# Expert layer 0: low parts of the input weights written tile by tile, and float32 input products for the last three ranks

## What was changed

The low parts of the two input matrices are written in the order tile, then column (`k m j`), so that the 128 columns of a tile lie side by side in `lows`; VectorE reads the words and their upper halves with a step of eight words for it. For ranks 5, 6 and 7 no low part of the input matrices is made: their gate and up products are one float32 matmul for each tile and half of D, in place of three bf16 ones, with the words of `raw` as the stationary operand (again every eighth) and with tokens whose high and low parts are summed in PSUM and copied as float32. The splits of six chunks on VectorE go from its order of steps.

```diff
+WHOLE_RANK = 5
...
+    def whole(self, i):
+
+        return self.FFN0 + 3 * WHOLE_RANK <= i < self.Q and (i - self.FFN0) % 3 != 2
...
     def low(self, eng, i):
         self.landed(eng, i)
+        if self.gathers(i) and (i - self.FFN0) % 3 != 2:
+            eng.tensor_tensor(self.lows[:, i % self.SLOTS, :].rearrange("p (k m j) -> p k m j", k=KD, m=HID0 // P),
+                              self.by_tile(self.raw[:, i % self.SLOTS, :]), self.by_tile(self.tops(i)), ALU.subtract).then_inc(self.s_lowv, 1)
+            return
...
+    def by_tile(self, t):
+
+        return t.rearrange("p (k j m) -> p k m j", k=KD, m=HID0 // P)
+
+    def low_tile(self, i, k, m):
+        return self.lows[:, i % self.SLOTS, k * HID0 + m * P:k * HID0 + (m + 1) * P]
...
+    def words(self, i):
+        return self.raw[:, i % self.SLOTS, :].rearrange("p (k c) -> p k c", k=KD)
...
     def part_of_dispatch(self, r, a, k):
+        if r >= WHOLE_RANK:
+            return self.S.ps[:, self.DB, k * RANK_CAPS[r]:(k + 1) * RANK_CAPS[r]]
...
-        for a in range(2):
-            for k in range(KD):
+        joined = r >= WHOLE_RANK
+        for k in range(KD):
+            for a in range(2):
                 for b in range(NT):
                     mm = pe.matmul(self.part_of_dispatch(r, a, k), self.zs[:, b, a, k:D:KD], self.place[:, b, self.slots(r)],
-                                   start=(b == 0), stop=(b == NT - 1))
+                                   start=(b == 0 and not (joined and a)), stop=(b == NT - 1 and not (joined and a == 0)))
...
+    def tokens_of(self, r):
+        tokens = self.ztr[:, r % 2, :]
+        return tokens.bitcast(F32) if r >= WHOLE_RANK else tokens
...
+    def in_weights(self, r, chunk, wp, k, m):
+        if r >= WHOLE_RANK:
+            return self.stream.words(chunk)[:, k, m:HID0:self.TILES]
+        return self.stream.low_tile(chunk, k, m) if wp == 1 else self.stream.part(chunk, 0, KD)[:, k, m:HID0:self.TILES]
...
-            for j, (wp, ap) in enumerate(PASSES):
+            passes = ((0, 0),) if r >= WHOLE_RANK else PASSES
+            for j, (wp, ap) in enumerate(passes):
...
-                        mm = pe.matmul(self.S.ps[:, bank, i * cap:(i + 1) * cap], self.stream.part(chunk, wp, KD)[:, k, m:HID0:self.TILES],
-                                       self.ztr[:, r % 2, at:at + cap], start=(i == 0 and j == 0 and k == 0),
-                                       stop=(j == 2 and k == KD - 1), skip_group_check=True)
+                        mm = pe.matmul(self.S.ps[:, bank, i * cap:(i + 1) * cap], self.in_weights(r, chunk, wp, k, m),
+                                       self.tokens_of(r)[:, at:at + cap], start=(i == 0 and j == 0 and k == 0),
+                                       stop=(j == len(passes) - 1 and k == KD - 1), skip_group_check=True)
...
-            steps = {1: 3, 2: 4, 4: 6, 5: 7, 6: 9, 7: 10, 11: 12, 12: 13, 14: 15, 15: 16, 16: 18, 17: 19, 18: 21, 19: 22}
+            steps = {1: 3, 2: 4, 4: 6, 5: 7, 6: 9, 7: 10, 11: 12, 12: 13}
```

More of the change, by code:

```diff
@@ L177, in on_vector @@
         if i < self.Q:
-            return (i - self.FFN0) % 3 != 2
+            return (i - self.FFN0) % 3 != 2 and not self.whole(i)
         return False
@@ L218, in low @@
                               ).then_inc(self.s_lowv if self.on_vector(i) else self.s_lowp, 1)
+    def words(self, i):
+        return self.raw[:, i % self.SLOTS, :].rearrange("p (k c) -> p k c", k=KD)
     def ready(self, eng, i):
         mine = self.on_vector(i)
-        eng.wait_ge(self.s_lowv if mine else self.s_lowp, (1 if mine else self.PIECES) * sum(self.on_vector(j) == mine for j in range(i + 1)))
+        eng.wait_ge(self.s_lowv if mine else self.s_lowp, (1 if mine else self.PIECES) * sum(self.on_vector(j) == mine and not self.whole(j) for j in range(i + 1)))
     def part(self, i, a, k, at=0, size=WIDTH):
@@ L1010, in dispatch @@
             pe.wait_ge(self.router.s_cwTs, 1)
-        for a in range(2):
-            for k in range(KD):
+        joined = r >= WHOLE_RANK
+        for k in range(KD):
+            for a in range(2):
                 for b in range(NT):
                     mm = pe.matmul(self.part_of_dispatch(r, a, k), self.zs[:, b, a, k:D:KD], self.place[:, b, self.slots(r)],
-                                   start=(b == 0), stop=(b == NT - 1))
+                                   start=(b == 0 and not (joined and a)), stop=(b == NT - 1 and not (joined and a == 0)))
         mm.then_inc(self.s_disp, 1)
+    def tokens_of(self, r):
+        tokens = self.ztr[:, r % 2, :]
+        return tokens.bitcast(F32) if r >= WHOLE_RANK else tokens
     def dispatched_high(self, act, r):
         act.wait_ge(self.s_disp, r + 1)
-        n = (2 if r < 3 else 4) * RANK_CAPS[r]
-        act.activation(self.ztr[:, r % 2, 0:n], self.S.ps[:, self.DB, 0:n], ACT.Copy).then_inc(self.s_za, 1)
+        n = (2 if r < 3 or r >= WHOLE_RANK else 4) * RANK_CAPS[r]
+        act.activation(self.tokens_of(r)[:, 0:n], self.S.ps[:, self.DB, 0:n], ACT.Copy).then_inc(self.s_za, 1)
     def dispatched_low(self, dve, r):
```

## The computation

```python
gate_logits = x @ Wg + bg
top_vals, top_idx = jax.lax.top_k(gate_logits, TOP_K)          # 2 of 8 experts
w = jax.nn.softmax(top_vals, axis=-1)
...
h = jnp.einsum('td,edh->eth', xf, W0) + b0[:, None, :]         # D 256 -> hidden 1024
g = jax.nn.silu(jnp.einsum('td,edh->eth', xf, W1) + b1[:, None, :])
y = jnp.einsum('eth,ehd->etd', h * g, W2) + b2[:, None, :]
out = jnp.einsum('te,etd->td', combine.reshape(n * s, NUM_EXPERTS), y)
```

## The kernel as it stood

| what | value |
|---|---|
| time, median of three runs | 310.05 us |
| time of the profiled execution | 308.04 us |
| its span on the slowest core | 306.0 us |
| PE (TensorE matmuls) busy | 264.0 us, 86% |
| PEld (its weight loads) busy | 211.3 us, 69% |
| DVE (VectorE) busy | 195.7 us, 64% |
| POOL (GpSimd) busy | 156.7 us, 51% |
| L1094 (input products), share of the chain that ended last | 17.4% |
| L217 on DVE (splits of 128x2048), 18 of them | 51.3 us |

### Its profile

How to read it: one execution, slowest core, us unless ns; L and a number is a source line. 1 busy time by engine, 2 the same in 40 slices (tenths; PEclk the granted TensorE clock), 3 DMA queues, 4 the chain that set the end, 5 groups by cost and what they waited for, 6 DMA issues and landing times.

```text
span 306.0 us, 6510 instructions; the slowest of 8 cores (298.2 to 306.0 us)
## 1 busy us (share of the span) xinstructions
PE 264.0 (86%) x2717; PEld 211.3 (69%) x2717; DVE 195.7 (64%) x384; ACT 116.9 (38%) x268; POOL 156.7 (51%) x171
## 2 busy tenths in 40 slices
PE   3898689597995999999989969889969479999992
PEld 2676544386894886789989937676737357888882
DVE  4598780869589266567998444886665872744442
ACT  2715030234252152344443344193133465653550
POOL 3364397199389363437997960133999940000000
PEclk9958959889798799999999999999989756999999
DMA  6993196096183066369868799900040000000001
GB/s 165 315 270 80 40 306 206 4 346 201 39 255 120 0 235 182 148 222 317 268 232 313 238 277 272 311 28 1 2 137 2 0 2 2 0 2 0 2 0 35
DMA packets 15122, 42.64 MB, mean 139 GB/s; under 512 B 1838, under 2 KB 8934, under 8 KB 11510
## 3 DMA queue, kind: packets, MB, share of 16 engines
q0 software_dynamic: 3456, 25.17, 25.2%
q1 hardware_dynamic: 11340, 16.93, 18.6%
q10 hardware_dynamic: 298, 0.14, 0.2%
HBM read 41.97 MB, written 0.26 MB: 138 GB/s over the span
## 4 chain that ended last, share of the span: by engine, by line
PE 69%; DVE 19%; issue 5%; ACT 5%; POOL 1%; DVEq 0%; POOLq 0%
PE banks L1094 17%; PE banks L1116 11%; PE banks L1246 7%; PE banks L1260 7%; PE banks L558 3%; PE banks L546 2%; DVE g_ws_lows L217 2%; PE banks L1814 2%; PE banks L1149 2%; PE banks L1530 2%; PE banks L1437 2%; PE banks L144 2%; DVE g_la_mx L1936 2%; DVE g_n_z L617 1%; DVE g_xa_pt L1618 1%
## 5 line engine op out<-in xcount | busy, mean ns | idle before, releaser
L217 POOL TENSOR_TENSOR g_ws_lows<-g_ws_raw 128x512 bf16<-128x512 f32 x80 | 87.1, 1123 | 11.2 <-DMA g_ws_raw<-in_L_xattn_Wkv 8.9
L195 POOL DMA_INDIRECT g_ws_raw<-in_L_ffn_W,g_ws_idx x24 | 33.1, 1378 | 48.9 <-PE banks L1094 27.5
L1094 PE MATMUL banks<-e_ztr,g_ws_raw 128*128 128x256 bf16 (+6 forms) x512 | 48.9, 248 | 3.3 <-DVE g_kv_v L580 3.3
L217 DVE TENSOR_TENSOR g_ws_lows<-g_ws_raw 128x2048 bf16<-128x2048 f32 x18 | 51.3, 2853 | 0.0
L1094 PEld LDWEIGHTS banks<-e_ztr,g_ws_raw 128*128 128x128 bf16 x512 | 43.4, 157 | 5.6 <-issue 3.7
L1185 DVE SCALAR_TENSOR_TENSOR banks<-banks,g_eb_col,g_e_acted 128x256 f32<-128x256 f32 (+6 forms) x64 | 19.6, 365 | 29.1 <-PE banks L1094 29.1
L1160 ACT ACTIVATE g_e_acted<-banks,g_eb_col 128x256 f32<-128x256 f32 (+6 forms) x64 | 19.7, 380 | 47.4 <-PE banks L1094 47.4
L1116 PE MATMUL banks<-g_ws_raw,g_e_hg 128*128 128x256 bf16 (+5 forms) x176 | 27.5, 284 | 3.7 <-DVE g_e_hg L1191 2.4
L1094 PE MATMUL banks<-e_ztr,g_ws_lows 128*128 128x256 bf16 (+6 forms) x256 | 27.3, 244 | 0.0
L1284 DVE TENSOR_TENSOR g_e_hg<-banks,g_e_hg 128x512 bf16<-128x512 f32 x16 | 11.1, 691 | 21.6 <-ACT g_e_hg L1279 21.6
L1116 PEld LDWEIGHTS banks<-g_ws_raw,g_e_hg 128*128 128x128 bf16 (+5 forms) x176 | 17.7, 106 | 10.0 <-DVE g_e_hg L1191 2.7
(11 more groups left out here) (334 smaller groups left out, 482.6 us busy)
## 6 DMA issues: line engine op xcount, KB each, us to landing
g_ws_raw<-in_L_ffn_w SPq DMA_DIRECT2D x16, 512.0 KB, 9.1
g_ws_raw<-in_L_xattn_Wkv SPq DMA_DIRECT2D x4, 1024.0 KB, 13.2
g_ws_raw<-in_L_xattn_Wq SPq DMA_DIRECT2D x1, 1024.0 KB, 7.5
g_ws_raw<-in_L_xattn_Wout SPq DMA_DIRECT2D x1, 1024.0 KB, 9.8
dp_ctx<-in_ctx SPq DMA_DIRECT2D x1, 512.0 KB, 5.4
g_ws_raw<-in_L_ffn_W,g_ws_idx POOLq DMA_INDIRECT x24, 8.7
g_sh_x<-in_x SPq DMA_DIRECT2D x1, 256.0 KB, 2.8
dp_win<-in_L_xattn_W_in SPq DMA_DIRECT2D x1, 256.0 KB, 6.2
```

Of the source, the lines that this page charges most:

```text
L195: pool.indirect_dma_start(out=self.raw[:, i % self.SLOTS, :], out_offset=None, in_=self.tables[which], in_offset=bass.IndirectOffsetOnAxis ...
L217: eng.tensor_tensor(self.lows[:, i % self.SLOTS, cols], self.raw[:, i % self.SLOTS, cols], self.tops(i)[:, cols], ALU.subtract).then_inc(s ...
L1094: mm = pe.matmul(self.S.ps[:, bank, i * cap:(i + 1) * cap], self.stream.part(chunk, wp, KD)[:, k, m:HID0:self.TILES], self.ztr[:, r % 2, a ...
```

## Expected

TensorE, bound by strided weight loads, was taken to set the pace in ranks 5 to 7. 310.05 + 4.5 - 1.3 - 0.9 = 312.4 us, plus 1.6 us for unseen prices, gave 314 us, between 307 and 326.

## Measured

Slower: a run takes 13.6% more time than it did.

The changed kernel takes 351.4 us (median of four runs, 350.5 to 354.36), the kernel before 309.43 us beside it: a ratio of 1.1358, 95% interval 1.1297 to 1.142. It is slower by 42 us. The span of the profiled execution went from 306.0 to 348.8 us on the slowest core, which is core 1 before and core 0 after.

| stage | before, us | after, us | difference |
|---|---|---|---|
| until the first input product | 58.9 | 62.7 | +3.8 |
| from there to the first product of rank 5 | 87.9 | 94.1 | +6.2 |
| ranks 5 to 7, to the last sum into x | 34.2 | 68.4 | +34.2 |
| the rest | 125.0 | 123.6 | -1.4 |

A forecast was written before the change was run, and what follows sets the result against it.

The forecast's parts named there:

- the six groups: Gate and up products of ranks 5 to 7 on TensorE: 3.7 us against 2.96 each, 4.5 us more in all.
- The allowance for unseen prices: 1.6 us added for float32 loads with a step and strided reads of VectorE's splits; past 322 us if either doubles.
- The gains: Ranks 5 to 7: 1.3 us from a wait after a split; ranks 3 and 4: 0.9 us from contiguous low tiles.
- The one gap of 1.27 us after a split: TensorE's wait after a VectorE split where ranks 5 to 7 run, counted as won.
- The strongest way to a faster kernel (302 us): Ranks 5 to 7: float32 record at 61.7 ns, group 2.0 us, six win 6 us; faster by over 2%: chance 0.10.

## Looking back

### Why the prediction was wrong

The prediction was 314 us, between 307 and 326; it came to 351.4 us. It forecast a small loss, with no change beyond 2% as the likeliest; the loss came, and 13.6% instead of 1.3%.

**The main cause, missed: the float32 weight loads read every eighth word.** The prediction took 116 ns a record from the router's float32 matmuls, whose weights lie side by side, and said the six groups would cost 4.5 us more "if the step of 32 bytes costs a float32 load nothing extra". That condition is the step that failed. With the step a record takes 241 ns, a group 7.8 us in place of 3.7 us, and six groups cost 6 x (7.8 - 2.96) = 29 us over the three bf16 passes. The run that changed nothing but the order of those weights, to side by side, brought the group to 3.70 us and the kernel from 351.4 to 316.69 us. With a step of 16 bytes a group took 7.66 us, with one of 8 bytes 3.89 us. So the price for float32 without a step was sized rightly, and 24.6 us of the 29 us are the step alone.

**The allowance for unseen prices was not an estimate.** 1.6 us was added for "float32 loads with a step, and the strided reads of VectorE's splits", neither of which any row showed. The first cost 24.6 us directly and, as the rows read, 7.6 us more through the clock, the second about 10 us. The prediction did say that the time passes 322 us if either doubles; both went that way (241 against 116 ns, and 4.02 against 2.28 us a split, 1.76 times), and yet the range ended at 326 us. A term without a row whose doubling is plausible belongs into the range with its full price: with a float32 record twice as long, six groups at 7.4 us cost 27 us more by the prediction's own numbers, and its sum comes to 335 us.

**VectorE's splits, mis-sized.** The strided reads cost 1.74 us a split. In the changed kernel the first input product starts 3.8 us later and the ranks 0 to 4 take 6.2 us longer on the slowest cores (2.3 and 6.5 us in the means of all eight). With the tile-by-tile splits alone, 16 of them, the kernel took 324.25 against 308.46 us. Here VectorE is on the path although it is far from full over the whole span (64% before): between 58.9 and 100 us it was busy 33.6 of 41.1 us, and a split of 7.90 us in place of 5.21 us kept TensorE idle for 5.88 us in place of 3.34 us.

**The granted clock, not foreseen.** In ranks 5 to 7 it was 1.00 before and a mean of 0.68 after. The strided float32 groups take the same time at either level (7.59 us at a mean of 0.90, 7.60 us at 0.50), but the bf16 matmuls between them slow down: 1.91 against 1.07 us for eight output products. With the float32 weights side by side the clock stayed at 1.00 and the stage shrank by 7.6 us more than its groups did. That this is the clock is read from the rows; no run held the clock up while keeping the strided loads. The Trainium skill's page "TensorE: Matmul & The Clock Gate", section "HAM oscillation", tells of idle gaps of TensorE that bring the clock down. In this trace it fell with no gap recorded: from 210.0 to 217.6 us TensorE was busy all the time, loading weights, and the granted clock was 0.50.

**The gains, right in kind and small in size.** Loads side by side do speed up the bf16 low passes (0.53 against 0.65 us for eight at 102 columns); the four groups of ranks 3 and 4 became 0.6 us shorter together, where 0.9 us was reckoned. The one gap of 1.27 us after a split is gone too: no idle time of TensorE is left in rank 5 of the changed kernel. The longer groups also give VectorE more time there, so this is not the splits alone. Neither matters beside the loss.

**The strongest way to a faster kernel (302 us)** needed a float32 record at the 61.7 ns of a strided bf16 matmul. Even side by side it takes 116 ns. The Trainium skill's page "TensorE: Matmul & The Clock Gate", section "Weight-path perf modes", says that the fast weight load is on for 128 bf16 weights and off for float32. The traces agree as far as they go: 28 ns for a bf16 matmul with two columns and side-by-side weights, 116 ns for a float32 record with eight.

### What to carry to other kernels

A stationary operand has its own access pattern, and where few columns are streamed it sets the time: price the load of that type with that step, and measure it if no row has it. A float32 matmul whose stationary words lie 16 or 32 bytes apart cost 479 to 481 ns here and more through the clock, three bf16 ones with steps of 32 and 16 bytes 185 ns. And moving a step from one engine's pattern to another's does not remove it: measure a split with the strided side on the read and on the write before putting it on a path that has no slack.

### What the runs showed of the hardware

- A float32 matmul in the code leaves two records. With 128 weights and 64 to 86 columns each took 115 to 116 ns side by side, 122 ns (3.89/32) with a step of 8 bytes, 239 ns with 16 bytes and 241 ns with 32 bytes.
- The strided float32 load took the same time at a granted clock of 0.50 as at 0.69 (7.70 and 7.83 us a group), and stretches of one group at 0.50 and 0.90 were 7.60 and 7.59 us; it does not follow TensorE's clock. A group of bf16 output products went from 1.07 to 1.91 us between full and half clock.
- With those loads back to back the granted clock fell to 0.50 with no idle time of TensorE recorded (from 210.0 to 217.6 us it was busy 7.60 of 7.60 us); with the same products loaded side by side it stayed at 1.00.
- VectorE's subtract of 2048 float32 words into bf16: 2.28 us in order, 4.02 us with steps of 32 bytes on both reads, 9.46 us with a step of 256 bytes on the write, in rows of 8 elements.
